# A 1-5-20 window ratio over group-normalised rows: first summed duo 34, first and last duos by pairs

**Profiler page.** One profiled execution on the slowest core, in us unless ns is written; L12 is line 12 of the kernel. 1 busy time (PEld: TensorE's weight loads), 2 busy tenths in 40 slices (PEclk: granted clock), 3 DMA queues, 4 the chain that ended last, 5 costly groups with the idle time before them and its releaser, 6 DMA issues.

```text
span 365.3 us, 7694 instructions
## 1 busy us (share of the span) xinstructions
PE 344.9 (94%) x2820; PEld 335.2 (92%) x2820; DVE 312.7 (86%) x624; ACT 269.6 (74%) x397; POOL 264.9 (73%) x211
## 2 busy tenths in 40 slices
PE   0999979999999999999998999999999999999991
PEld 0999979999999999999998999999999999999981
DVE  1999984666669999999997689999999999999975
ACT  1455549989999989999665767777777777778751
POOL 5000036788888888888747799999999999999721
PEclk9999999999999999999999999999999999999997
DMA  8999500379989886222222054777767777766778
GB/s 235 327 328 327 167 2 0 100 236 287 280 280 286 265 259 175 86 89 88 86 88 77 11 131 87 175 174 172 173 158 166 165 163 161 159 151 148 164 168 264
DMA packets 70821, 62.63 MB, mean 171 GB/s; under 512 B 1408, under 2 KB 66944, under 8 KB 70784
## 3 DMA queue, kind: packets, MB, share of 16 engines
q1 hardware_dynamic: 66464, 50.34, 44.7%
q0 software_dynamic: 4320, 11.80, 18.1%
HBM read 25.17 MB, written 25.17 MB: 138 GB/s over the span
## 4 chain that ended last, share of the span: by engine, by line
PE 70%; DVE 7%; ACT 5%; issue 2%; POOL 1%; DVEq 0%; POOLq 0%; ACTq 0%
PE N L579 22%; PE U L570 15%; PE S L570 12%; PE D L579 11%; PE D L625 5%; PE S L579 5%; DVE late_triples L724 3%; ACT xs L505 2%; ACT xc L469 1%; ACT q L523 1%; POOL xc L389 1%; DVE N L845 1%; DVE ratio L840 1%; ACT u L486 1%; ACT q L529 0%
## 5 line engine op out<-in xcount | busy, mean ns | idle before, releaser
L389 POOL TENSOR_TENSOR xc<-xs,mean_c 128x768 f32<-128x768 f32 x64 | 125.1, 1958 | 47.2 <-DVE mean_c L733 45.2
L398 POOL TENSOR_TENSOR xs<-xs,ratio 128x768 f32<-128x768 f32 x33 | 60.1, 1823 | 33.9 <-DVE ratio L851 33.8
L851 DVE SCALAR_TENSOR_TENSOR ratio<-ratio,N 128x768 f32<-128x768 f32 x63 | 60.1, 954 | 6.4
L840 DVE SCALAR_TENSOR_TENSOR ratio<-D,q 128x768 f32<-128x768 f32 x50 | 47.7, 954 | 17.2 <-ACT q L529 17.2
L845 DVE SCALAR_TENSOR_TENSOR N<-N,q 128x768 f32<-128x768 f32 x63 | 60.3, 957 | 2.3 <-PE N L579 1.8
L523 ACT ACTIVATE q<-D 128x768 f32<-128x768 f32 x50 | 40.5, 810 | 24.6 <-PE D L625 14.0
L529 ACT ACTIVATE q<-q 128x768 f32<-128x768 f32 x64 | 54.0, 844 | 2.0
L570 PE MATMUL S<-b,xc 128*128 128x128 f32 x432 | 54.1, 275 | 0.0
L579 PE MATMUL N<-b_r,xs 128*128 128x138 f32 (+2 forms) x384 | 52.2, 284 | 0.0
L570 PEld LDWEIGHTS S<-b,xc 128*128 128x128 f32 x432 | 51.2, 191 | 0.0
L579 PE MATMUL N<-b,xs 128*128 128x138 f32 x372 | 50.0, 283 | 0.0
(11 more groups left out here) (99 smaller groups left out, 563.6 us busy)
## 6 DMA issues: line engine op xcount, KB each, us to landing
out<-xs SPq DMA_DIRECT2D x31, 768.0 KB, 4.1
xs<-x SPq DMA_DIRECT2D x8, 1536.0 KB, 14.9
xs<-x SPq DMA_DIRECT2D x16, 768.0 KB, 5.2
xs<-ratio POOLq DMA_DIRECT2D x30, 384.0 KB, 4.1
out<-xs SPq DMA_DIRECT2D x1, 384.0 KB, 4.3
out<-xs SPq DMA_DIRECT2D x2, 192.0 KB, 3.4
```

The source lines that it names most:

```text
L389: nc.gpsimd.tensor_tensor(pairs(xc[:, n % XC_RING, :]), pairs(x_flat(n)), mean, ALU.subtract)\
L398: nc.gpsimd.tensor_tensor(x_flat(n), x_flat(n), ratio[:, n % RATIO_RING, :], ALU.add)\
L840: nc.vector.scalar_tensor_tensor(t1, in_bank(d_bank(n)), -TINY, pairs(q[:, n % Q_RING, :]), ALU.add, ALU.mult).then_inc(t1_ready, 1)
L851: nc.vector.scalar_tensor_tensor(t1, t1, 2.0, in_bank(N), ALU.add, ALU.mult).then_inc(ratio_ready, 1)
```

**Timings so far.**

| | before |
|---|---|
| median of 3 runs (lowest to highest) | 366.86 us (366.82 to 368.39) |
| profiled execution, its own time | 367.2 us |
| its span | 365.3 us |
| TensorE (PE) busy | 344.9 us, 94% |
| VectorE (DVE) busy | 312.7 us, 86% |
| ScalarE (ACT) busy | 269.6 us, 74% |
| GpSimd (POOL) busy | 264.9 us, 73% |
| share of PE in the chain that ended last | 70% |

**Task.**

```python
def _gn(v, G=32, eps=1e-05):            # per image and group of 6 channels
    g = v.reshape(B_, H_, W_, G, C_ // G)
    m = jnp.mean(g, axis=(1, 2, 4), keepdims=True)
    s = jnp.var(g, axis=(1, 2, 4), keepdims=True)
    return ((g - m) / jnp.sqrt(s + eps)).reshape(v.shape)

# v = _gn(x); box_sum: sliding sum of a width, zero padded, from w // 2 before
s = box_sum(v, 2, 5)                         # along w
num = box_sum(s * s, 3, 20)                  # along c
d = box_sum(box_sum(v * v, 2, 5), 3, 20)
denum = d * c1[None, None, :, None]          # c1: how many of the 5 columns are inside
out = x + jnp.nan_to_num(num / denum, nan=1.0)
```

**Modification.** Duo 34 becomes the first summed one. For that the scale is made directly behind the ratio of duo 30 (it was made ahead of the ratio of duo 31), in free columns of a PSUM bank of S, and S of duo 33 waits for it; GpSimd's `normalise` of duo 34 comes behind its addition of duo 30. Centring and square of duo 32 are made by pairs, and U of duo 32 starts with the first pair. For the last two duos (62, 63) roots, squares and the three quotient operations go by pairs; GpSimd adds the pairs of duo 62 and the first pair of duo 63, VectorE adds the second pair of duo 63.

```diff
--- before.py
+++ after.py
@@ -54,7 +54,7 @@
 
 
 
-FIRST_SUMMED = DUOS + 3
+FIRST_SUMMED = DUOS + 2
 SUM_RING = 2
 PITCH = C + C_LO
 REACH = PITCH + C
@@ -66,6 +66,9 @@
 LOAD_DUOS = LOAD_STEPS * STEP_DUOS
 
 
+TAIL = 2
+
+
 BOX_AHEAD = 2
 SQUARE_AHEAD = 3
 CENTRE_AHEAD = 4
@@ -146,7 +149,9 @@
         padded, ends, heads, of_20 = (padded_0, padded_1), (end_0, end_1), (head_0, head_1), (of_20_0, of_20_1)
         rows_of = lambda line: line[:, 0:PAIR * PITCH].rearrange("p (r c) -> p r c", r=PAIR)[:, :, 0:C]
         squares_ps = U[:, 1, 0:PADDED]
-        group_var_ps, newton_ps = beside[1][:, 3 * GROUPS:4 * GROUPS], m2_sum[1]
+        group_var_ps = beside[1][:, 3 * GROUPS:4 * GROUPS]
+
+        root_ps, newton_ps = S[:, 1, PCOLS:PCOLS + GROUPS], S[:, 1, PCOLS + GROUPS:PCOLS + 2 * GROUPS]
 
         loaded0 = [sem(f"loaded0_{j}") for j in range(LOADS)]
         loaded1 = [sem(f"loaded1_{j}") for j in range(len(LATE_SETS))]
...
@@ -240,6 +253,13 @@
 
             return DUOS <= n < TOTAL - STEP_DUOS
 
+        def in_tail(n):
+            return n >= TOTAL - TAIL
+
+        def nth_pair(n, i):
+
+            return (n - TOTAL + TAIL) * DUO + i + 1
+
         def own_pairs(n):
 
             return 1 if summed(n) else DUO
@@ -309,9 +329,14 @@
                     sp.wait_ge(stored[t % 2], 16 * (t // 2))
                 if accumulated(n):
 
-                    sp.wait_ge(t1_ready, min(n + STEP_DUOS + RATIO_RING, TOTAL))
-                    if n + STEP_DUOS + RATIO_RING > TOTAL:
+                    later = n + STEP_DUOS - 1 + RATIO_RING
+                    if later >= TOTAL:
+                        sp.wait_ge(tail_t_ready, 2 * nth_pair(later - 1, 0) - 1)
                         wait_added(sp, n + STEP_DUOS - 1)
+                    elif in_tail(later):
+                        sp.wait_ge(tail_t_ready, 2 * nth_pair(later, 0) - 1)
+                    else:
+                        sp.wait_ge(t1_ready, later + 1)
                 else:
                     sp.wait_ge(out_ready, n + STEP_DUOS)
                 sp.dma_start(dram_rows(out, n, STEP_DUOS), x_rows(n, STEP_DUOS)).then_inc(stored[t % 2], 16)
@@ -330,11 +355,11 @@
                 store(t)
             for t in range(STEPS, BATCH * STEPS - 1):
                 store(t)
-            sp.wait_ge(out_ready, DUOS + 1)
+            sp.wait_ge(out_ready, DUOS + DUO)
             sp.dma_start(dram_rows(out, LAST - 1), x_rows(LAST - 1)).then_inc(stored[1], 16)
             for i in range(DUO):
                 first = ROWS - DROWS + i * PAIR
-                sp.wait_ge(tail_ready, i + 1)
+                sp.wait_ge(tail_ready[i], 1)
                 sp.dma_start(out[BATCH - 1, first:first + PAIR, :, :].rearrange("h w c -> w h c"),
                              x_rows(LAST)[:, i * PAIR:(i + 1) * PAIR, :]).then_inc(stored[0], 16)
             sp.wait_ge(stored[0], 16 * (BATCH * STEPS // 2 + DUO))
@@ -386,11 +411,23 @@
                     pool.wait_ge(xc2_ready, m + 1)
                     pool.wait_ge(s_ready, m + 1 - RAW_DUOS)
                 mean = mean_c[b][:, :, :].rearrange("p r c -> p (r c)").unsqueeze(1).to_broadcast([128, DUO, PCOLS])
+                if n == DUOS:
+                    for i in range(DUO):
+                        nc.gpsimd.tensor_tensor(pairs(xc_of(n))[:, i, :], pairs(x_flat(n))[:, i, :], mean[:, i, :],
+                                                ALU.subtract).then_inc((first_xc_ready, xc_ready)[i], 1)
+                    return
                 nc.gpsimd.tensor_tensor(pairs(xc[:, n % XC_RING, :]), pairs(x_flat(n)), mean, ALU.subtract)\
                   .then_inc(xc_ready, 1)
 
             def finish(n):
 
+                if in_tail(n):
+                    for i in range(DUO if n < LAST else 1):
+                        pool.wait_ge(tail_ratio_ready, nth_pair(n, i))
+                        nc.gpsimd.tensor_tensor(pairs(x_flat(n))[:, i, :], pairs(x_flat(n))[:, i, :],
+                                                pairs(ratio[:, n % RATIO_RING, :])[:, i, :], ALU.add)\
+                          .then_inc(out_ready if n < LAST else tail_ready[0], 1)
+                    return
                 pool.wait_ge(ratio_ready, n + 1)
                 if accumulated(n):
                     pool.dma_start(x_flat(n), ratio[:, n % RATIO_RING, :], accum_op=ALU.add).then_inc(added[(n - DUOS) % RATIO_RING], 16)
@@ -433,7 +470,7 @@
             pool.wait_ge(mean_ready, 1)
             for n in range(CENTRE_AHEAD):
                 centre(n)
-            for n in range(TOTAL - 1):
+            for n in range(TOTAL):
                 m = n + CENTRE_AHEAD
                 if m == DUOS:
                     finish(n)
@@ -443,12 +480,14 @@
                     pool.wait_ge(mean_ready, 2)
                 if m < TOTAL:
                     centre(m)
-                if summed(m):
+                if summed(m) and m != FIRST_SUMMED:
                     normalise(m)
                 if summed(n + BOX_AHEAD):
                     add_sums(n + BOX_AHEAD)
                 if m != DUOS:
                     finish(n)
+                if m == FIRST_SUMMED:
+                    normalise(m)
 
         @block.scalar
         def _(act):
@@ -460,6 +499,15 @@
 
             def square_xc(n):
 
+                if n == DUOS:
+                    act.wait_ge(first_xc_ready, 1)
+                    act.wait_ge(u_ready, n - LATE_RING + 1)
+                    nc.scalar.activation(pairs(xc2_of(n))[:, 0, :], pairs(xc_of(n))[:, 0, :], ACT.Square)\
+                      .then_inc(first_xc2_ready, 1)
+                    act.wait_ge(xc_ready, n + 1)
+                    nc.scalar.activation(pairs(xc2_of(n))[:, 1, :], pairs(xc_of(n))[:, 1, :], ACT.Square)\
+                      .then_inc(xc2_ready, 1)
+                    return
                 act.wait_ge(xc_ready, n + 1)
                 if n == RAW_DUOS:
                     act.wait_ge(n_ready, (XC2_SLOT + LATE_SLOTS) * STEP_DUOS)
@@ -527,6 +575,20 @@
 
                 act.wait_ge(r0_ready, n + 1)
                 nc.scalar.activation(q[:, n % Q_RING, :], q[:, n % Q_RING, :], ACT.Square).then_inc(q_ready, 1)
+
+            def roots_by_pairs(n):
+
+                act.wait_ge(t2_ready, n - Q_RING + 1)
+                for i in range(DUO):
+                    if i == 0:
+                        act.wait_ge(tail_d_ready, n - TOTAL + TAIL + 1)
+                    else:
+                        act.wait_ge(d_ready, n + 1)
+                    of_pair = pairs(q[:, n % Q_RING, :])[:, i, :]
+                    nc.scalar.activation(of_pair, d_bank(n)[:, i, 0:PCOLS], ACT.Abs_reciprocal_sqrt, bias=-TINY)\
+                      .then_inc(tail_r0_ready, 1)
+                    act.wait_ge(tail_r0_ready, nth_pair(n, i))
+                    nc.scalar.activation(of_pair, of_pair, ACT.Square).then_inc(tail_q_ready, 1)
 
             act.wait_ge(b5d_ready, 1)
             nc.scalar.activation(q[:, 0, 0:1], c1_row[:, 0:1], ACT.Abs_reciprocal_sqrt)
@@ -546,8 +608,11 @@
             square_xc(2)
             square_raw(0)
             for n in range(TOTAL):
-                take_root(n)
-                square_root(n)
+                if in_tail(n):
+                    roots_by_pairs(n)
+                else:
+                    take_root(n)
+                    square_root(n)
                 if n + BOX_AHEAD < TOTAL:
                     keep_u(n + BOX_AHEAD)
                 if n + SQUARE_AHEAD < TOTAL:
@@ -557,21 +622,24 @@
                 square_box(n + BOX_AHEAD)
                 if n == VAR_AT:
                     act.wait_ge(group_var_ready, 1)
+                    nc.scalar.activation(root_ps, dev_sum[:, :], ACT.Abs_reciprocal_sqrt)
                     nc.scalar.activation(mean_sum[:, :], dev_sum[:, :], ACT.Abs_reciprocal_sqrt).then_inc(root_ready, 1)
 
         @block.tensor
         def _(pe):
 
-            def box5(bank, rows, weights, own=DUO):
+            def box5(bank, rows, weights, own=DUO, wait_second=None):
 
                 for i in range(own):
+                    if i and wait_second:
+                        wait_second()
                     for j in range(CHUNKS):
                         chunk, at = slice(128 * j, 128 * (j + 1)), i * PCOLS + 128 * j
                         mm = nc.tensor.matmul(bank[:, i, chunk], rows[:, at:at + 128], weights[:, :],
                                               start=True, stop=True)
                 return mm
 
-            def box20(bank, data, b, own=DUO):
+            def box20(bank, data, b, own=DUO, pair_ready=None):
 
                 for i in range(own):
                     for j, (first, end) in enumerate(SPAN):
@@ -579,6 +647,8 @@
                         mm = nc.tensor.matmul(bank[:, i, first:end], data[:, at:at + 128],
                                               b20_r[b][:, SPAN_AT[j]:SPAN_AT[j + 1]], start=j == 0,
                                               stop=j == CHUNKS - 1, skip_group_check=True)
+                    if pair_ready and i == 0:
```

(72 more changed lines are left out.)

**Effect.** About level: a run takes 0.30% less time than it did.

| | before | changed |
|---|---|---|
| median (lowest to highest) | 367.18 us (366.77 to 368.46), 22 runs | 365.88 us (365.48 to 367.28), 22 runs |
| ratio, 95% interval | | 0.9970 (0.9960 to 0.9979) |
| span of the profiled execution | 365.3 us | 363.8 us |
| TensorE, VectorE busy | 344.9, 312.7 us | 344.8, 314.7 us |
| ScalarE, GpSimd busy | 269.6, 264.9 us | 270.4, 267.4 us |

The change makes the kernel 1.3 us (0.3%) faster; 2.7 us were forecast. In either kernel 7 of the 22 executions took about 1.3 us more than the rest (368.15 to 368.46 us before, 366.72 to 367.28 us changed), and the medians of the other 15 (367.03 and 365.75 us) differ by 1.3 us as well. The spans of the two profiled executions differ by 1.5 us, and the two traces say where.

What follows compares the result with a forecast made beforehand. TensorE, busy 20.00 of 20 us behind the first centring of image 1, was taken to set the pace. Gains of 0.95 + 0.73 + 1.0 = 2.7 us gave 364.1 us, range 363.1 to 365.5 us.

Steps and rivals of the forecast that it cites:

- the start of image 1: Centring and square of duo 32 by pairs let TensorE start U sooner, winning 0.95 us of 0.96 us idle time.
- the end: After TensorE's last D, work by pairs ends near 360.5 us, not 361.72 us; stores may cost 0.2 us: 1.0 us won.
- one more duo whose window sums are taken off TensorE: One more summed duo costs TensorE one 0.66 us matmul in place of half of D and half of U: 0.73 us saved.
- its step: At the new summed duo: 0.73 us saved, scale ready near 202.8 us, about 2.5 us of GpSimd's 3.8 us lead left.
- The feared loss: GpSimd can't absorb two added operations; TensorE waits 0.15 us per duo over 30 duos, 4.5 us: 368.7 us; slower given 0.06.
- The wait for the scale: Scale made sooner, near 202.8 us, before the box sums that need it start at about 203.4 us; no loss counted.

**Why the prediction was wrong.**

The forecast was 364.1 us, a gain of 2.7 us, from three terms (366.86 less 2.7 is 364.2 us, a slip of 0.1 us); the change gave 1.3 us in the medians and 1.5 us in the spans. The direction was right, the size was not: two of the three terms were too large, the start of image 1 by 0.5 us and the end by 0.6 us, and a wait of 0.2 us had been put at nothing.

**What made the kernel faster: mainly one more duo whose window sums are taken off TensorE.** TensorE is busy without a gap from there to its last D (149.00 of 149 us), and its lead over the kernel before grew from 0.31 us to 1.05 us over that one duo, 0.74 us; the forecast had 0.73 us. That term held, as far as the two traces tell it; no run took this duo alone back. Most of the rest of its step held too: the scale came in time but for 0.19 us, and GpSimd's added work ended 2.4 us ahead of its matmul at the new duo, and 2.5 us ahead near 242 us, where 2.5 us had been expected. The feared loss, TensorE waiting for GpSimd's sums at each duo, didn't come.

**The start of image 1 by pairs: forecast 0.95 us, measured 0.4 us.** The forecast took TensorE's idle time of 0.96 us for what could be won. U, the box sums of the first centred duo of image 1, did start 1.02 us earlier. But the work behind U has a second releaser that had been hidden: N of duo 30, with the averages in front of it, waits for the ratio of duo 29, which VectorE finishes at 195.78 us, after its work on the variance of image 1. Half of the won time turned into 0.20 us of waiting, a slower run-in of the averages (0.80 in place of 0.56 us) and a second half of U that waits for its square (1.70 in place of 1.60 us). With the start made whole again the kernel took 366.35 us, and TensorE was 0.40 us later; with about 1 us of VectorE work left out in front of that ratio, TensorE was 0.43 us earlier. Both show that VectorE's ratio is the floor.

**The wait for the scale: forecast none, measured 0.19 us.** The estimate put the scale near 202.8 us, ahead of the box sums at 203.4 us. The copies that write it began at 202.50 us as reckoned but took 1.34 us in place of 0.43 us, since GpSimd's addition (201.74 to 203.55 us) was under way; with GpSimd's order changed so that it was idle, they took 0.43 us and the wait was gone. The Trainium skill, page SBUF — State Buffer, section Who interferes with whom, says that a VectorE copy in its two-port mode and a GpSimd instruction exclude each other, and that the one that comes first keeps the shared ports to its end. The trace agrees: the copies end at 203.84 us, 0.29 us behind the addition's end.

**The end by pairs: forecast 1.0 us, measured 0.4 us.** The computation won even more than forecast: the last addition came 1.8 us earlier by the pairs alone (the forecast had 1.2 us; VectorE's half operations began 0.47 us apart where 0.55 us had been counted). The step that failed is the next one, that the stores would cost only 0.2 us more. In both kernels the end is a drain: the last four duos, 1.57 MB, go out at about 325 GB/s, and the end lies 6.7 us (before) and 6.9 us (changed) behind the issue of the store of duos 60 and 61, wherever the last addition lies. That issue moved from 358.60 to 356.88 us. Of these 1.72 us about 1.1 us come from TensorE's lead and 0.6 us from the pairs. By the traces the pairs' part could win only the idle time that the DMA engines had in front of this store: about 0.5 us between 359 and 360 us in the kernel before, none in the changed kernel, where they are full from 355 us to the end. With the last duos whole again (366.17 us) the last addition was 1.7 us later, the engines idled for 0.5 us again, and the span was only 0.4 us longer. With 384 KB of the output not stored (364.78 us) the span was 1.1 us shorter though the computation ended at the same time. The Trainium skill, page DMA: Bandwidth & Descriptors, section Anatomy of one DMA — SWDGE (gpsimd) path, gives a transfer a fixed part of about 2.0 us beside the bytes. It is stated there for transfers that GpSimd issues, and these stores are SyncE's. In the kernel before, 6.7 us from the issue to the end of the span less 4.8 us for the bytes leaves 1.9 us, which is near.

The sum by the traces: 0.09 us before the changed part, 0.41 us at the start, -0.19 us for the scale, 0.74 us for the duo and, as what remains, 0.45 us at the end make the 1.5 us between the spans.

What stays open: why the accumulating DMA of duo 61 took 4.9 us to land where that of the kernel before took 4.3 us. The store of duos 58 and 59, issued 1.04 us behind it in the changed kernel and 2.6 us behind it before, is not the reason: with the last duos whole again it was issued 2.6 us behind it (351.86 and 354.47 us), and the accumulating DMA still took 5.0 us.

**What to carry to other kernels.**

Idle time in front of an instruction is an upper bound of what an earlier input wins; look up the next wait of the same engine and when its releaser ends, and take the smaller of the two. At the end of a kernel, look at the DMA engines before the time of the last arithmetic, and count the bytes that are still to go: stores that are issued earlier win no more than the idle time that the engines have in front of them, and once the engines are full to the end, only fewer bytes, or an earlier start of the whole drain, can win more. An operation moved to another place meets other neighbours: give it the time that it has beside them.

**What the runs showed of the hardware.**

Two VectorE copies of 128x192 float32, SBUF to SBUF, took 0.43 us with GpSimd idle and 1.34 us beside a GpSimd addition in SBUF, and then ended 0.29 us behind it. The DMA engines moved 320 to 336 GB/s into HBM at the end of the kernel, with a share of 0.99 to 1.05. The last accumulating DMA of 384 KB, SBUF to SBUF, took 4.3 us to land in the kernel before and 4.8 to 5.1 us in the changed one and its variants. And in the one execution with less VectorE work TensorE's granted clock was 0.50, the level of 1.2 GHz, in 50 to 53 us: twelve matmuls that begin at 50.03 us took 2.77 us, where the same twelve took 1.50 us in the changed kernel (49.99 us), and all further work lay about 1 us later. Ahead of the fall TensorE had worked from 30 to 47 us at a clock of 1.00 and had then been idle for 1.96 us up to 49.39 us; in the changed kernel it was idle for 1.57 us at that place, and the clock stayed at 1.00.
